# Value matmuls of an attention kernel: eight units of scores in a row instead of four

### Which function is being tuned?

```python
def attention(k, q, v, Wk, bk, Wq, bq, Wc, bc):          # 16 heads of 16
    kp, qp = k @ Wk.T + bk, q @ Wq.T + bq
    kh, qh, vh = (heads(a) for a in (kp, qp, v))         # (B, 16, 512, 16)
    att = softmax(einsum('bhqd,bhkd->bhqk', qh, kh) / 4)
    y = einsum('bhqk,bhkd->bhqd', att, vh)
    return merge(y) @ Wc.T + bc

def ffn(x, ...):                                          # 32 experts of width 128, top 4, and a shared one of 512
    ...
    return routed + silu(x @ sgate_w.T) * (x @ sup_w.T) @ sdown_w.T

x = x + attention(ctx, layernorm(x), ctx, ...)
x = x + ffn(layernorm(x), ...)
```

### Which lines change?

The batches of value matmuls become eight units long and are half as many: they run at every eighth slot, two tiles of keys after another, and signal after each four units as before. The ring of probabilities grows from eight places to twelve: three of the new ones are a new buffer (the constant `ones` now lies in it until it has been copied), the fourth is the former buffer `rest`. For that, the remainders of the projections' split into bfloat16 parts are computed in place.

```diff
-P_RING = 8
+P_RING = 12
+PV_UNITS = 2 * GH
...
-        expo = [weights[:, at + i * T:at + (i + 1) * T] for i in range(P_RING)]
+        expo = [weights[:, i:i + T] for i in range(at, E * WORDS, T)]
...
-        cT, cn, xnT, full0, full1, rest, part0, part1 = cut(early, [C * T] * 3 + [T] * 3 + [3 * T // 2] * 2)
+        cT, cn, xnT, full0, full1, expo_e, part0, part1 = cut(early, [C * T] * 3 + [T] * 3 + [3 * T // 2] * 2)
+        expo_x = sb("expo_x", [P, 3 * T])
+        expo += cut(expo_x, [T] * 3) + [expo_e]
...
-        ones = sb("ones", [3, T], BF16)
+        ones = expo_x[0:3, 0:T // 2].bitcast(BF16)
...
-            link(eng.tensor_tensor(rest[:, :], f[:, :], p[:, 0, :], ALU.subtract))
-            link(eng.tensor_copy(p[:, 1, :], rest[:, :]))
-            eng.tensor_tensor(p[:, 2, :], rest[:, :], p[:, 1, :], ALU.subtract).then_inc(split, 1)
+            link(eng.tensor_tensor(f[:, :], f[:, :], p[:, 0, :], ALU.subtract))
+            link(eng.tensor_copy(p[:, 1, :], f[:, :]))
+            eng.tensor_tensor(p[:, 2, :], f[:, :], p[:, 1, :], ALU.subtract).then_inc(split, 1)
...
-                if last % GH == GH - 1 and 0 <= last < ALL:
-                    first = last - (GH - 1)
+                if last % PV_UNITS == PV_UNITS - 1 and 0 <= last < ALL:
+                    first = last - (PV_UNITS - 1)
...
                     pe.wait_ge(exp_done, last + 1)
-                    for j in range(GH):
-                        mm = pe.matmul(o_bank[0][32 * j:32 * (j + 1), :], vaug[b % 2][:, t, h + j, :],
-                                       expo[(first + j) % P_RING], start=t == 0, stop=t == QT - 1)
-                    mm.then_inc(pv_done, 1)
+                    for n in range(first, last + 1):
+                        g, b, h, t, j = unit(n)
+                        mm = pe.matmul(o_bank[0][32 * j:32 * (j + 1), :], vaug[b % 2][:, t, h, :],
+                                       expo[n % P_RING], start=t == 0, stop=t == QT - 1)
+                        if j == GH - 1:
+                            mm.then_inc(pv_done, 1)
```

More of the change, by code:

```diff
@@ L211, in build @@
         at += 2 * vwords
-        expo = [weights[:, at + i * T:at + (i + 1) * T] for i in range(P_RING)]
-        assert at + P_RING * T <= E * WORDS
+        expo = [weights[:, i:i + T] for i in range(at, E * WORDS, T)]
         xres = sb("xres", [P, NT, D])
@@ L232, in chunks @@
             return ap.rearrange("p (c n) -> p c n", c=n)
-        cT, cn, xnT, full0, full1, rest, part0, part1 = cut(early, [C * T] * 3 + [T] * 3 + [3 * T // 2] * 2)
+        cT, cn, xnT, full0, full1, expo_e, part0, part1 = cut(early, [C * T] * 3 + [T] * 3 + [3 * T // 2] * 2)
         cT, cn, xnT = chunks(cT, C), chunks(cn, QT), chunks(xnT, C)
         full = [full0, full1]
+        expo_x = sb("expo_x", [P, 3 * T])
+        expo += cut(expo_x, [T] * 3) + [expo_e]
+        assert len(expo) == P_RING
         part = [chunks(p.bitcast(BF16), 3) for p in (part0, part1)]
```

### What did one profiled run look like?

One profiled execution on the slowest core, in us unless ns is written; L12 is line 12 of the kernel. 1 busy time (PEld: TensorE's weight loads), 2 busy tenths in 40 slices (PEclk: granted clock), 3 DMA queues, 4 the chain that ended last, 5 costly groups with the idle time before them and its releaser, 6 DMA issues.

```text
span 586.1 us, 11246 instructions
## 1 busy us (share of the span) xinstructions
PE 518.6 (88%) x2811; PEld 300.6 (51%) x2812; DVE 386.0 (66%) x1231; ACT 310.3 (53%) x642; POOL 273.4 (47%) x370
## 2 busy tenths in 40 slices
PE   3376999998999888989998898989999999999991
PEld 2132223333343233323423555539999999999661
DVE  3567697668968778888774237335666666666278
ACT  2211666675665655646567212126777777778210
POOL 5712650260813372503352047725777778777300
PEclk9767999999999898988999999998999999999996
DMA  6466284036500169101101995874655556555495
GB/s 195 140 204 192 71 198 91 29 93 164 114 2 29 55 198 247 60 1 39 57 13 47 375 433 195 274 223 131 178 171 174 172 167 177 171 174 157 184 371 217
DMA packets 60104, 90.57 MB, mean 155 GB/s; under 512 B 8262, under 2 KB 50854, under 8 KB 59558
## 3 DMA queue, kind: packets, MB, share of 16 engines
q1 hardware_dynamic: 47862, 64.72, 36.8%
q0 software_dynamic: 7680, 21.37, 10.2%
q10 hardware_dynamic: 4528, 4.07, 2.1%
HBM read 55.56 MB, written 34.28 MB: 153 GB/s over the span
## 4 chain that ended last, share of the span: by engine, by line
PE 62%; DVE 15%; DMA 8%; SPq 7%; issue 5%; ACT 2%; POOL 1%; ACTq 0%; DVEq 0%
PE m_bank L794 15%; PE o_bank L701 7%; PE m_bank L687 6%; PE s_bank L675 6%; PE misc L615 4%; DVE mx L1287 4%; PE s_bank L804 4%; PE s_bank L784 4%; PE misc L804 4%; SPq L509 3%; DMA weights<-mturn 3%; PE s_bank L737 2%; PE m_bank L737 2%; SPq L447 2%; PE misc L638 2%
## 5 line engine op out<-in xcount | busy, mean ns | idle before, releaser
L1287 DVE TENSOR_REDUCE mx<-m_bank 128x1 f32<-128x512 f32 x256 | 163.7, 680 | 59.7 <-PE m_bank L687 58.8
L903 ACT ACTIVATE weights<-s_bank 128x512 f32<-128x512 f32 x256 | 141.3, 605 | 99.6 <-PE s_bank L675 99.2
L687 PE MATMUL m_bank<-weights 96*128 96x512 bf16 x256 | 103.4, 409 | 27.7 <-DVE mx L1287 14.6
L1116 POOL DMA_INDIRECT choice_rows<-late,dest_k x96 | 94.1, 980 | 33.5 <-POOL dest_k L1108 22.5
L675 PE MATMUL s_bank<-weights 99*128 99x512 bf16 x256 | 98.8, 393 | 7.6 <-DMA weights<-mturn 5.8
L794 PE MATMUL m_bank<-late,early 128*128 128x128 f32 x768 | 103.0, 278 | 0.1
L794 PEld LDWEIGHTS m_bank<-late,early 128*128 128x128 f32 x768 | 94.9, 194 | 0.4 <-ACT early L934 0.3
L1077 POOL DMA_INDIRECT slot_rows<-xrow,slot_i x64 | 62.4, 975 | 47.5 <-DVEq L1278 27.9
L701 PE MATMUL o_bank<-weights 128*32 128x512 f32 x512 | 71.2, 629 | 0.0
L687 PEld LDWEIGHTS m_bank<-weights 96*128 96x128 bf16 x256 | 29.2, 115 | 77.5 <-DVE mx L1287 47.5
L675 PEld LDWEIGHTS s_bank<-weights 99*128 99x128 bf16 x256 | 26.0, 102 | 68.2 <-ACT weights L903 31.2
(11 more groups left out here) (169 smaller groups left out, 751.9 us busy)
## 6 DMA issues: line engine op xcount, KB each, us to landing
late<-slot_rows SPq DMA_DIRECT2D x96, 134.0 KB
weights<-in_wall SPq DMA_DIRECT2D x4, 3072.0 KB, 21.5
weights<-parts SPq DMA_DIRECT2D x36, 256.0 KB, 5.4
weights<-choice_rows SPq DMA_DIRECT2D x16, 512.0 KB, 5.4
parts<-early SPq DMA_DIRECT2D x16, 384.0 KB, 2.5
slot_rows<-zeros SPq DMA_DIRECT2D x33, 134.0 KB, 3.0
weights<-parts SPq DMA_DIRECT2D x18, 128.0 KB, 2.6
early<-in_ctxT SPq DMA_DIRECT2D x4, 512.0 KB, 5.1
```

Of the source, the lines that this page charges most:

```text
L687: pe.matmul(m_bank[n % M_BANKS][:, :], qs[b % 2][0:SHIFT_ROW, h, t:T:QT], ks[b % 2][0:SHIFT_ROW, h, :], start=True, stop=True).then_inc(m_ ...
L903: act.activation(expo[s % P_RING], s_bank[s % S_BANKS][:, :], ACT.Exp, scale=SCALE).then_inc(exp_done, 1)
L1116: pool.indirect_dma_start(choice_rows, bass.IndirectOffsetOnAxis(ap=dest_k[r][:, 0:1], axis=0), yo[:, r, :], None).then_inc(z_out[r], 16)
L1287: dve.tensor_reduce(mx[:, g % 2, t * GH + j:t * GH + j + 1], m_bank[n % M_BANKS][:, :], AX.X, ALU.max, negate=True).then_inc(m_done, 1)
```

### How fast was the old version?

| | before |
|---|---|
| median of three runs | 584.33 us |
| profiled execution: its own time / span of the profile | 587.87 / 586.1 us |
| busy over the whole span: TensorE, VectorE, ScalarE, GpSimd | 518.6, 386.0, 310.3, 273.4 us |
| stretch 100 to 200 us (attention): TensorE, VectorE, ScalarE busy; granted clock | 92.58, 78.43, 60.78 us; 0.98 |
| stretch 200 to 300 us (attention): TensorE, VectorE, ScalarE busy; granted clock | 91.82, 82.73, 57.96 us; 0.93 |
| value matmuls (line 701): first and last start | 63.3 and 322.0 us |

### Did it help?

Slower: a run takes 2.9% more time than it did.

The changed kernel takes 600.48 us (median of 4 runs, 597.57 to 604.02), the kernel before beside it 583.5 us: a ratio of 1.0293, 95% interval 1.025 to 1.0337. It is slower by 17 us. The profiled execution has a span of 601.3 us (586.1 before) and a mean granted clock of 0.937 (0.951).

The account below looks back on a forecast made before the run. The prediction took TensorE to set the pace in attention, with VectorE a close second. It summed 584.3 - 7 (batch entries and exits saved) + 9 (VectorE running dry) = 586 us, with 576 to 598 us in 8 cases of 10.

Parts of the forecast that it names:

- Each avoided entry and exit of a batch: TensorE in attention: half of 64 batch entries and exits go, 0.25 us each, saving 8 us at most, 3 us at least.
- VectorE runs dry for 0.75 us in 10 to 12 rounds: Attention: three banks of maxima cannot cover the doubled pause; TensorE pays back 12 x 0.75 = 9 us waiting for banks.
- The strongest way to a slower end: Attention: if VectorE runs dry in all 32 rounds, each loses 0.75 - 0.25 us, giving 600 us.
- the sum: Whole kernel: 584.3 us, minus 7 for saved entries and exits, plus 9 for VectorE running dry, gives 586 us.
- The larger ring and the subtraction in place: Ring of probabilities and projections' remainders: they remove no wait that the trace shows.

### Why was the prediction wrong?

**The main cause: the batch was moved out of the place where it hid a DMA.** The prediction had the time unchanged at 586 us; it was 600.48 us, outside the range of 576 to 598 us. The units (128 keys by 512 queries of a head) are worked through in groups of 16. The first scores of each group wait for the rows of its maxima, which four DMAs copy into their operand; the scores start 4.1 us after SyncE issues the first of these DMAs (at one boundary, before and after). With batches of four, the third batch of a group (1.09 us of TensorE) lay in that time. With batches of eight it is joined to the fourth and lies behind the boundary between the groups, and TensorE, which runs in program order, stands there: waits for these rows grew from 4.1 to 12.4 us, and the mean step over a boundary from 0.84 to 1.46 us. With the waits removed from both kernels (scores without these rows) the changed one took 582.97 us instead of 600.48, and the other 3.6 us less than with them, 580.32 us, so about 14 of the 17 us hang on them (17.5 - 3.6 us). With batches of four throughout, and only the third of each group's four moved behind the boundary, the kernel took 600.9 us: the new place alone, with no pause longer than before, costs as much as the whole change. That the two sums agree so closely is partly chance: the longer batches bring a gain and costs of their own, below, which nearly cancel (2.7 us are left without the waits for the rows).

**Step by step.**

- *Each avoided entry and exit of a batch saves up to 0.25 us of TensorE, 3 to 8 us in all.* Right at full clock: a batch of eight holds TensorE for 1.95 us, two of four hold it for 2.18 us, so 0.23 us x 32 = 7.4 us. The Trainium skill says under "TensorEngine Tiling (Array Packing)", Key Properties, that changing the tiling mode drains TensorE; the trace agrees, with 0.84 us in which no weights of the scores are loaded behind the last loads of a batch, now once for eight units.
- *VectorE runs dry for 0.75 us in 10 to 12 rounds, and TensorE pays 9 us for it as waits for banks.* This is the step that failed. VectorE did run dry: its idle time for TensorE's products rose from 58.8 to 72.9 us. TensorE did not pay in the way that was said: its waits for VectorE were 10.6 us before and 10.1 us after, 17 times each. The timeline suggests why: in the middle of a group, VectorE does most of the split of the maxima into bfloat16 parts during the long pause (168.51 to 170.37 us of the changed kernel's trace); no run isolates this.
- *The strongest way to a slower end: VectorE dry in all 32 rounds, 600 us.* The time came out close to that by luck, through another mechanism, as the kernel with the third batch of four moved shows: no pause was doubled there, and it took 600.9 us.
- *What the sum left out.* It priced what a batch of eight adds beside itself and put at nothing what the moved batch had been covering; that was 8.3 us of waits for the rows (12.4 - 4.1 us). The wait was in the profile of the kernel before: TensorE already waited for DMAs of these rows, 4.1 us in six places, so at those six boundaries the cover was used up. Of the 15 x 1.09 = 16.4 us of work moved behind the boundaries, 8.3 us came back as waits for the rows in the changed kernel, and 12.0 us where only the third batch of four was moved. It also had no term for the clock, and none for other work of TensorE: its transposes, projections and router products waited 5.6 us for a copy of ScalarE and an addition of VectorE, in rows that the kernel before does not have. All three traces with batches of eight have these waits (5.6, 5.7 and 5.7 us), those with batches of four at most 1.2 us; how the long batch delays these results was not isolated.
- *The larger ring and the subtraction in place change nothing.* Right within the runs' spread: with these alone the kernel took 583.24 us, a ratio of 0.9995 (0.9961 to 1.0029).

**The clock took part of the gain.** The mean granted clock from 60 to 340 us fell from 0.97 to 0.94. Six of the 32 batches of the changed kernel ran at the lower level, 3.4 to 3.6 us instead of 1.86 us; before, four of 64 were slow, 1.6 to 1.9 us instead of 1.00. Against 32 x 1.86 = 59.5 us and 64 x 1.00 = 64 us at full clock, the batches took 69.3 and 66.8 us, so 9.8 and 2.8 us were lost. All six lie in stretches of granted clock 0.50 that begin behind waits of TensorE of 0.4 to 1.8 us, for the rows, for VectorE or for ScalarE; but not every such wait is followed by one (1.02 us at 161.56 us, and the batch at 161.89 ran at full clock). That the longer waits lowered the clock is read from this order and was not isolated. The Trainium skill, "TensorE: Matmul & The Clock Gate", What's actually happening, calls these two levels 1.2 and 2.4 GHz and puts the choice down to how busy TensorE has been; this trace agrees with the two levels, 1.92 and 3.59 us for the same batch.

**What stays open.** The 2.7 us between the two kernels without the waits for the rows were not taken apart by a run; in their traces the batches cost the same (66.0 and 66.3 us), and the waits of TensorE's transposes, projections and router products for that copy and that addition are 5.7 us and none. Nor is the length harmless everywhere. With the split of the maxima started two units earlier no wait for the rows was left, but the changed kernel still took 593.74 us against 578.0 us for the other with the same edit, nearly as much between them as before; its waits for VectorE's maxima were 21.5 us against 11.2 us. So the waits for the rows are what the change cost in the order of work as it stood, and taking them away by an earlier split does not make the long batches pay. That the split, now ahead of the batch instead of beside it, is what makes the difference is read from the timeline and was not isolated by a run. A place of the batch of eight that covers the rows and leaves the split in the pause was not tried.

### What carries over to other kernels?

Before work is moved on an engine that runs in program order, ask what latency it covers where it stands: find the next instruction on that engine that waits for a DMA, and see whether the work lies between the issue and that wait. A wait that already shows there says that the slack is used up at that place, so much of what is taken from the stretch comes back: here 8.3 us of 16.4 us in one kernel and 12.0 us in another. And a long uninterrupted batch can starve an engine that lives on what stands behind it; work of its own in that time may fill the pause, and moving that work can turn one wait into another.

### What did the runs show of the hardware that was not expected?

Four small DMAs issued one after another on SyncE (3.00 us of issue) held up the scores for longer than their issue: from the first issue to the first scores of a group it was 4.0 to 4.6 us at all boundaries but one where TensorE waited for them, in the kernel before, the changed one and the one with the third batch of four moved (5.95 and 5.45 us at the remaining one, before and changed). And the kernel before still had something to gain there: with the products for the maxima, and so their split and its DMAs, two units further ahead it took 578.0 us, a ratio of 0.9896 (0.9861 to 0.993).
